# Three stages rearranged in a four-layer network kernel: scan normalisation, group norm and image loads

### What does this kernel compute?

```
x = x + spline(_gn(x))      # layer 0: cubic B-splines, weights per channel
x = x + relu(irfft(R * rfft(dct(_gn(x)))) + _gn(x) @ W.T + b)    # layer 1: 32 x 32 modes kept
x = x + scan(_gn(x))        # layer 2: for each of 256 rows, in order:
                            #   carry = relu(conv_row(row + carry) + b)   (5 taps along the row)
x = x + gelu(irfftn(K * rfftn(_gn(x))) + _gn(x) @ W + b)         # layer 3: 16 x 16 modes kept
```

### What does the change do?

In `scan`, each part of a block's normalisation is issued one row earlier; the part issued ahead of a block's last row belongs to the block after the next. Layers 1 and 3 lose their norm stage: its instructions go into `forward`, into VectorE's stream behind the statistics, into TensorE's at groups 13 to 15 and into ScalarE's at group 14; the products of the norm take PSUM bank 5, so five banks instead of six are left to the transposed tiles, and the first weights of `mix` are fetched during `forward`. The first 16 of a pair's 64 chunks are read into the upper half of `arena` during the preceding `inverse`, for the first pair beside the constants; they are not read again in the loading stage. The last pair's layers stand outside the loop.

```diff
--- before.py
+++ after.py
@@ -166,6 +166,9 @@
                 eng.wait_ge(c_cleared, 3)
                 for dst, src in block_loads:
                     eng.dma_start(dst, src).then_inc(c_loaded, 16)
+                for u in range(16):
+                    eng.dma_start(ARENA[:, 8192 + u * CH:8192 + (u + 1) * CH].rearrange("p (n f) -> p n f", f=P),
+                                  x_v[u]).then_inc(S("fetched_ahead"), 16)
                 eng.wait_ge(c_loaded, 16 * (len(const_loads) + len(block_loads)))
 
             @block.gpsimd
@@ -244,6 +247,14 @@
 
         LS = 8
 
+        AHEAD = [ARENA[:, 8192 + u * CH:8192 + (u + 1) * CH] for u in range(2 * LS)]
+
+        def fetch_ahead(eng, p):
+
+            for u in range(2 * LS):
+                eng.dma_start(AHEAD[u].rearrange("p (n f) -> p n f", f=P), x_v[p * (2 * NCH) + u])\
+                   .then_inc(S("fetched_ahead"), 16)
+
         def load_images(p):
 
             def it(t, u):
@@ -254,22 +265,35 @@
             with nc.Block() as block:
                 @block.sync
                 def _(eng):
-                    with eng.Fori(0, 2 * NCH // LS) as t:
+                    def fetch(t, u):
+                        eng.dma_start(slot[u].rearrange("p (n f) -> p n f", f=P), x_v[it(t, u)])\
+                           .then_inc(loaded[u], 16)
+
+                    for u in range(LS):
+                        fetch(2, u)
+                    with eng.Fori(3, 2 * NCH // LS) as t:
                         for u in range(LS):
                             eng.wait_ge(free, it(t, u) + 1)
-                            eng.dma_start(slot[u].rearrange("p (n f) -> p n f", f=P), x_v[it(t, u)])\
-                               .then_inc(loaded[u], 16)
+                            fetch(t, u)
 
                 @block.tensor
                 def _(eng):
-                    with eng.Fori(0, 2 * NCH // LS) as t:
+                    def turn(t, u, src):
+                        eng.wait_ge(free, it(t, u) + 1)
+                        stand_alone(eng)
+                        for n in range(NT):
+                            last = eng.transpose(PS[:, u, :].rearrange("p (f n) -> p n f", n=NT)[:, n, :],
+                                                 src[:, n * P:(n + 1) * P], ident[:, :])
+                        last.then_inc(turned, 1)
+
+                    eng.wait_ge(S("fetched_ahead"), (p + 1) * (2 * LS * 16))
+                    for t in range(2):
                         for u in range(LS):
-                            eng.wait_ge(loaded[u], (p * (2 * NCH // LS) + t + 1) * 16)
-                            eng.wait_ge(free, it(t, u) + 1)
-                            for n in range(NT):
-                                last = eng.transpose(PS[:, u, :].rearrange("p (f n) -> p n f", n=NT)[:, n, :],
-                                                     slot[u][:, n * P:(n + 1) * P], ident[:, :])
-                            last.then_inc(turned, 1)
+                            turn(t, u, AHEAD[t * LS + u])
+                    with eng.Fori(2, 2 * NCH // LS) as t:
+                        for u in range(LS):
+                            eng.wait_ge(loaded[u], (p * (2 * NCH // LS - 2) + t - 1) * 16)
+                            turn(t, u, slot[u])
 
                 @block.scalar
                 def _(eng):
@@ -315,101 +339,101 @@
 
             return p * 2 if layer == 1 else PAIRS * 2 + p
 
-        def fetch_weights(eng, p, layer, t):
+        def fetch_weights(eng, p, layer, i):
 
             pack = r_pack if layer == 1 else k_pack
-            for u in range(2):
-                i = t * 2 + u
-                if t:
-                    eng.wait_ge(S("mixed"), weight_uses(p, layer) * 2 + i - 1)
-                eng.dma_start(RT[u][:, 0:pack.shape[2]], pack[i]).then_inc(S(f"weights_{u}"), 16)
+            if i >= 2:
+                eng.wait_ge(S("mixed"), weight_uses(p, layer) * 2 + i - 1)
+            eng.dma_start(RT[i % 2][:, 0:pack.shape[2]], pack[i]).then_inc(S(f"weights_{i % 2}"), 16)
+
+        NORM_LINKS = {0: 13, 1: 12, 2: 11, 3: 12}
+
+        def norm_vector(eng, p, layer, sums):
+
+            DV = NORM_LINKS[layer]
+            nmm = 3 if layer in (1, 3) else 2
+            pe_done, act_done = S(f"norm_pe_{layer}"), S(f"norm_act_{layer}")
+            ch = Chain(eng, S(f"norm_chain_{layer}"), p * DV, alone=True)
+            for e in range(2):
+                ch.link(eng.bn_aggr(mv[:, 2 * e:2 * e + 2], stats[:, e * NCH * 6:(e + 1) * NCH * 6]))
+            eng.wait_ge(pe_done, p * nmm + 1)
+            ch.link(eng.tensor_copy(gmean, sums[0]))
+            ch.link(eng.tensor_tensor(dmean, mv[:, 0:4:2], gmean, ALU.subtract))
+            ch.link(eng.tensor_tensor(dsq, dmean, dmean, ALU.mult))
+            ch.link(eng.tensor_tensor(pvar, dsq, mv[:, 1:4:2], ALU.add))
+            eng.wait_ge(pe_done, p * nmm + 2)
+            ch.link(eng.tensor_scalar(geps, sums[1], EPS, None, ALU.add))
+            eng.wait_ge(act_done, p + 1)
+            ch.link(eng.reciprocal(nscale, gstd))
...
+        def norm_tensor(eng, p, layer, sums, n):
+
+            DV = NORM_LINKS[layer]
+            dch, pe_done = S(f"norm_chain_{layer}"), S(f"norm_pe_{layer}")
+            eng.wait_ge(dch, p * DV + (2, 6, 9)[n])
+            lhs, rhs = ((group, mv[:, 0:4:2]), (group, pvar), (wc, nshift))[n]
+            eng.matmul(sums[n], lhs[:, :], rhs, start=True, stop=True).then_inc(pe_done, 1)
+
+        def norm_scalar(eng, p, layer):
+
+            eng.wait_ge(S(f"norm_chain_{layer}"), p * NORM_LINKS[layer] + 7)
+            eng.activation(gstd, geps, ACT.Sqrt).then_inc(S(f"norm_act_{layer}"), 1)
 
         def norm(p, layer):
 
-            DV = {0: 13, 1: 12, 2: 11, 3: 12}[layer]
-            NMM = 3 if layer in (1, 3) else 2
-            dch, pe_done, act_done = S(f"norm_chain_{layer}"), S(f"norm_pe_{layer}"), S(f"norm_act_{layer}")
+            sums = [PS[:, n, 0:2] for n in range(2)]
...
-                        fetch_weights(eng, p, layer, 0)
...
-                        eng.memset(STAGE_B, 0.0)
...
+                    norm_vector(eng, p, layer, sums)
...
@@ -564,7 +588,8 @@
 
             NG = 16
             NT4 = 4 * NG
-            TB = 6
+            TB = 5
+            sums = [PS[:, 5, 8 * n:8 * n + 2] for n in range(3)]
             KM = MODE_K[layer]
             use = p if layer == 1 else PAIRS + p
             turned, tilec = S("turned_back"), S("tile_copied")
@@ -582,9 +607,9 @@
                 return t % 4 // 2 * 8 + t // 8
 
             with nc.Block() as block:
-                if layer == 3:
-                    @block.sync
-                    def _(eng):
+                @block.sync
+                def _(eng):
+                    if layer == 3:
                         for k in range(8):
                             for e in range(2):
                                 src = scanned[k * 8:(k + 1) * 8, :, ds(p * 2 + e, 1), :].rearrange(
@@ -592,6 +617,16 @@
                                 dst = X[:, e * HW + k * 4 * CH:e * HW + (k + 1) * 4 * CH]
                                 eng.dma_start(dst.rearrange("p (c n) -> p c n", c=8), src)\
                                    .then_inc(fetched[e * 8 + k], 16)
+                    eng.wait_ge(fold, (use + 1) * NG)
+                    fetch_weights(eng, p, layer, 0)
+                    eng.wait_ge(hfold, use * 2 + 2)
+                    fetch_weights(eng, p, layer, 1)
+
+                @block.gpsimd
+                def _(eng):
+                    eng.wait_ge(vturn, (use + 1) * 8)
+                    stand_alone(eng)
+                    eng.memset(STAGE_B, 0.0)
 
                 @block.vector
                 def _(eng):
@@ -599,7 +634,11 @@
                         at, cols = tile_columns(t)
                         if layer == 3 and t % 8 in (0, 2):
                             eng.wait_ge(fetched[piece(t)], (p + 1) * 16)
-                        eng.bn_stats(stats[:, at * 6:at * 6 + 6], X[:, cols])
+                        last = eng.bn_stats(stats[:, at * 6:at * 6 + 6], X[:, cols])
+                    last.then_inc(S("stats_done"), 1)
+                    eng.wait_ge(S("stats_done"), use + 1)
+                    stand_alone(eng)
+                    norm_vector(eng, p, layer, sums)
                     for b in range(1, 8, 2):
                         eng.wait_ge(vturn, use * 8 + b + 1)
                         eng.tensor_copy(SPEC_T[:, b * CH:(b + 1) * CH], PS[:, b, :]).then_inc(vt_d, 1)
@@ -626,7 +665,7 @@
                         if g >= 4:
                             eng.wait_ge(v_copied, use * (NG // 2) + g // 2 - 1)
                         rhs = TURN[g % 2].rearrange("p (e n f) -> p e n f", e=2, f=P)
-                        o = PS[:, TB + g // 2 % 2, g % 2 * 256:g % 2 * 256 + 256]
+                        o = PS[:, 6 + g // 2 % 2, g % 2 * 256:g % 2 * 256 + 256]
                         for q in range(Q):
                             for e in range(2):
```

(85 more changed lines are left out.)

### What did one profiled run look like?

One profiled execution on the slowest core, in us unless ns is written; L12 is line 12 of the kernel. 1 busy time (PEld: TensorE's weight loads), 2 busy tenths in 40 slices (PEclk: granted clock), 3 DMA queues, 4 the chain that ended last, 5 costly groups with the idle time before them and its releaser, 6 DMA issues. The chain is left out here.

```text
span 9314.1 us, 176409 instructions
## 1 busy us (share of the span) xinstructions
PE 7547.6 (81%) x65184; PEld 3617.8 (39%) x65184; DVE 6456.3 (69%) x9378; ACT 5532.2 (59%) x6368; POOL 620.5 (7%) x279
## 2 busy tenths in 40 slices
PE   5976986995897797697698699588888787778877
PEld 2243243243334224224324323333333555555555
DVE  6966976885896796696697688567766455555554
ACT  5943962981892693495297288177776444444444
POOL 0000000000000000000000000045554000000000
PEclk9988997997998898898899899799999898889988
DMA  6826844953871881783584485267777233444432
GB/s 193 213 69 215 217 113 157 227 124 138 235 172 59 267 207 48 243 216 86 194 222 116 158 225 138 115 226 249 245 244 250 105 108 116 155 155 154 145 132 105
DMA packets 751561, 1572.75 MB, mean 169 GB/s; under 512 B 59280, under 2 KB 322704, under 8 KB 715920
## 3 DMA queue, kind: packets, MB, share of 16 engines
q1 hardware_dynamic: 750736, 1561.70, 55.8%
HBM read 1024.60 MB, written 536.87 MB: 168 GB/s over the span
## 5 line engine op out<-in xcount | busy, mean ns | idle before, releaser
L511 ACT ACTIVATE arena<-arena,spline_knots 128x2048 f32<-128x2048 f32 x1536 | 2971.8, 1997 | 273.6 <-DVE arena L471 273.3
L528 PE MATMUL ps<-arena,spline_weights 128*32 128x512 f32 x24576 | 2746.3, 596 | 130.6 <-ACT arena L511 130.6
L471 DVE TENSOR_SCALAR arena<-arena,spline_knots 128x2048 f32<-128x2048 f32 x1536 | 2060.0, 1343 | 332.4 <-PE ps L528 181.9
L528 PEld LDWEIGHTS ps<-arena,spline_weights 128*32 128x32 f32 x24576 | 749.5, 111 | 2046.2 <-issue 1602.6
L1031 PE MATMUL ps<-images,w_taps 128*128 128x512 f32 x2048 | 943.5, 607 | 211.6 <-DVE images L1003 211.6
L1003 DVE SCALAR_TENSOR_TENSOR images<-ps,small,images 64x512 f32<-64x512 f32 x1024 | 767.9, 750 | 340.2 <-ACT images L956 194.3
L839 PE MATMUL ps<-images,wc_scaled 128*128 128x512 f32 x2048 | 962.2, 610 | 36.6 <-ACT arena L855 23.5
L602 DVE BATCH_NORM_STATS2 stats<-images 128x6 f32<-128x512 f32 x1024 | 615.5, 678 | 197.6 <-DMA images<-scanned 195.0
L679 ACT ACTIVATE arena<-ps 128x512 f32<-128x512 f32 x1024 | 532.4, 604 | 308.4 <-PE ps L620 308.2
L1031 PEld LDWEIGHTS ps<-images,w_taps 128*128 128x128 f32 x2048 | 367.0, 190 | 787.4 <-issue 666.8
L620 PE MATMUL ps<-ident,images 128*128 128x128 f32 x4096 | 524.6, 284 | 165.6 <-DMA images<-scanned 150.1
(11 more groups left out here) (118 smaller groups left out, 7278.7 us busy)
## 6 DMA issues: line engine op xcount, KB each, us to landing
arena<-turned_x SPq DMA_DIRECT2D x2048, 256.0 KB, 4.8
arena<-in_x SPq DMA_DIRECT2D x512, 256.0 KB, 4.4
turned_x<-images SPq DMA_DIRECT2D x128, 1024.0 KB, 7.4
mid<-images SPq DMA_DIRECT2D x32, 4096.0 KB, 27.6
images<-mid SPq DMA_DIRECT2D x64, 2048.0 KB, 14.4
scanned<-images SPq DMA_DIRECT2D x64, 2048.0 KB, 7.6
images<-scanned SPq DMA_DIRECT2D x128, 1024.0 KB, 11.8
out<-arena SPq DMA_DIRECT2D x512, 256.0 KB, 3.4
```

The source lines that it names most:

```text
L471: eng.tensor_scalar(SQ[n % 4], U4[i % 3], ktab[:, at + d:at + d + 1], ktab[:, at + 3 + d:at + 4 + d], ALU.max, ALU.min).then_inc(clamped, 1)
L511: eng.activation(SQ[n % 4], SQ[n % 4], ACT.Square, bias=ktab[:, at + 8 + d:at + 9 + d]).then_inc(squared, 1)
L528: last = eng.matmul(PS[q * C:(q + 1) * C, i % 4 * 2 + part, :], diag[:, at:at + C], SQ[n % 4][:, q * SC:(q + 1) * SC], start=(d == 0 and p ...
```

### How fast was the old version?

| quantity | value |
|---|---|
| time, median of 3 (lowest to highest) | 9317.86 us (9293.23 to 9320.37) |
| profiled execution: its own time, its span | 9315.69 us, 9314.1 us |
| TensorE, VectorE, ScalarE, GpSimd busy | 81%, 69%, 59%, 7% of the span |
| first pair: store to `mid` issued; first chunk of the next pair transposed | 764.61 us; 808.22 us |
| first pair, norm 1: first instruction; end of the last | 606.01 us; 613.35 us |
| last instruction of `forward` before it | ends at 605.72 us |
| layer 3, statistics in `forward` (L602), idle until data from `scanned`, all eight pairs | 195.0 us |
| scan, 6100 to 7100 us: VectorE (L1003) waits for the normalisation (L956) | 167.2 us in 59 waits |
| the same stretch: the normalisation waits for rows from `mid` | 54.5 us in 57 waits |

### Did it help?

The kernel needs nearly the same time, 0.46% more.

The changed kernel takes 9356.25 us (median; 9348.34 to 9369.73) against 9320.2 us (9293.23 to 9335.59) in the same set of runs: ratio 1.0046, 95% interval [1.0032, 1.0059]. It is slower by 36 us between the medians, 43 us by the ratio (30 to 55). The profiled execution took 9365.86 us, its span is 9364.2 us.

What follows compares the result with a forecast made beforehand. The scan was taken to be bound by a ring through the load, 20.9 us per block; 240 - 91 - 56 - 16 = +77 us gave 9395 us, between 9300 and 9460, slower at 0.75.

Steps and rivals of the forecast that it cites:

- The ring through the load: Scan: load, normalise, ReLU, add, store, next load close within one block, 20.9 us instead of 17.03, +240 us over about 62 blocks.
- The ring's longest term: Scan: a load lands 14.1 us after its issue behind a store, out of 20.9 us per block.
- late by 0.4 us: Scan before the change: a load with four rows to land already came about 0.4 us late; now it has three.
- The sum: Whole kernel: scan 240, loading -91, layer 1 norm -56, layer 3 norm -16, together +77 us.
- The price of VectorE's removed wait: Scan: VectorE's 2.81 us wait per block for the last normalisation goes, worth up to 64 x 2.8 = 180 us.
- the time of about 8975 us: Whole kernel: if the load lands early enough, the scan gains 180 us instead; chance of faster 0.12.
- Norm inside `forward` of layer 3, -16 us: Layer 3: TensorE would wait at group 13 for the last statistics, so only 2 us saved each, -16 us.
- Norm inside `forward` of layer 1, -56 us: Layer 1: norm stands alone about 7.3 us, 7.9 with the barrier; nearly all hidden inside forward, -56 us.
- Loading, -91 us: Loading at a pair's start: a quarter of 64 loads read beforehand saves about 11.4 us, eight times, -91 us.

### Why the direction was right and the loss half as large as forecast

The changed kernel is 36 us slower between the medians, 43 us by the ratio (1.0046, interval 1.0032 to 1.0059); forecast were 77 us. The main cause is the scan: with its order of normalisation alone put back, the kernel took 9124.9 us instead of 9356.3. That kernel's ratio to the one before is 0.9807 (0.9791 to 0.9823): the rest of the change gains 1.9%, about 180 us, and the new order of the scan costs about 225 us (231 between the medians, 223 by the two ratios), more than all that. From load to load a block of four rows took 20.83 us instead of 17.03, because each load now waited for the one before it: ScalarE normalises the first part of that load's rows ahead of the ReLU that finishes a block, and the next load is issued behind that block's store.

**The ring through the load: right.** The forecast said that the first part of a block's normalisation, placed ahead of the ReLU of the row before, would close a ring within one block: load, normalise, ReLU, add, store, next load, 20.9 us instead of 17.0, and so 240 us in all. The trace shows 20.83 us in one turn (14.30 to the landing, 2.08, 1.24, 2.35, 0.82 to the next load), 21.1 us on the mean, and the stage grew by 239.5 us. That the order makes the ring only together with the load's place behind the wait for the finished block and its store was shown by issuing the load ahead of the wait for the finished block: with the new order kept, the time fell to 9088.1 us and the block to 16.7 us.

**The ring's longest term, 14.1 us for a load to land behind a store: right.** It was carried over from a row of the kernel before and measured 14.3 us. The store ahead of it makes up part of it: issued 0.6 us behind a store, a 2 MB load took 14.3 to 14.5 us, and in the kernel before with the two issues exchanged, with hardly any store in flight, 10.6 us. With the load ahead it is the store that is late, 15.8 us instead of 6.3. The Trainium skill, page "DMA: Bandwidth & Descriptors", section "Queues, rings and completion order", says that each SDMA engine consumes the descriptors of a ring in order; these landings agree with it.

**That the load was already late by 0.4 us before the change: true of the row, but slack.** The idle time stood there and lay on no path. With the load issued earlier in the kernel before, the wait vanished and the time did not move (ratio 0.9998, 0.9989 to 1.0008). ScalarE then waited longer for VectorE. The sum did not use this lateness.

**The price of VectorE's removed wait, up to 180 us, and with it the time of about 8975 us: wrong.** VectorE waits 2.8 us per block for the last part of the normalisation, and the forecast held that the change would gain all of that if the load came in time. This was the upside and not part of the sum. With the parts moved so that the last ends a row earlier and the first starts no earlier, the wait went and the kernel took 9106.5 us, only 18 us less than with the old order. The transfers stand close behind: with the load issued ahead of the store as well, the block came down to 16.6 us and no further, and the time to 9079.5 us, 45 us below that of the old order. That the transfers are the bound and not the engines shows at the scan's beginning, where rows had been loaded ahead: there a block took 14.65 us. A wait of 2.8 us in a block of 17.0 us was worth 0.3 to 0.45 us.

**Norm inside `forward` of layer 3, -16 us: the mis-sized term.** The sum counted only 2 us saved per pair; the step that failed is "TensorE would wait at group 13 for the last statistics, hence for the last transfer". Norm and `forward` together fell by 44.1 us, 5.5 us per pair. TensorE did not wait: in the pair looked at, the aggregated statistics were ready at 7584.74 us, and TensorE reached the product that needs them at 7589.45 us; in the other seven pairs it came 2.9 to 4.7 us after them as well. VectorE was done with the last data before TensorE was done with the groups ahead of that product. A row of the kernel before would have told it: VectorE, done with the statistics, idle 17.18 us until TensorE had transposed the first piece of the spectrum. This term was 28 us off, and the traces' difference, 50.1 us, missed the sum by 27 us; the other misses nearly cancel.

**Norm inside `forward` of layer 1, -56 us: nearly right.** It was -45.0 us. The stage is gone from each pair, 7.6 us where the sum had 7.9, and `forward` grew by 2.0 us (628.0 to 643.8 us over eight), where the sum had 0.9.

**Loading, -91 us: right.** It was -97.6 us. The stage moves its bytes at 351 to 359 GB/s with the DMA engines busy 0.92 to 0.93 of the time, so a quarter of the reads, done during the preceding `inverse`, came off in full: `inverse`, which now has them beside it, took 852.2 us over the eight pairs and 851.8 us before. The first pair, whose reads stand beside the constants, gained 8.2 us, each other pair 12.8 us, where the sum had 11.4.

`mix` was not counted and fell by 9.2 us over sixteen; no run isolates why, nor the 7.6 us that the remaining stages grew.

### What carries over to other kernels?

Before a consumer is moved ahead, follow what stands behind it in its engine's stream: if something there feeds, over other engines, the issue of the consumer's own input, the move closes a ring, and its length can be added up from the rows before anything is built. The length of a wait is not the price of its removal: 2.8 us per block were worth 0.45 us at most here, since the transfers, 4 MB in 16.6 us, stood close behind a block of 17.06 us. Such a next bound is to be looked for before a wait is priced. And where a stage starts late for its data, look at its end as well, since the engine that finishes last decides whether something inserted there costs.

### What did the runs show that I had not expected?

A load and a store that ran together saved little over one after the other. With the load issued ahead of the store in the kernel before, where they hardly met, a 2 MB load took 10.6 us (9.8 us where no store was in flight at all) and a 2 MB store 6.3 us, 16.1 to 16.9 us in all. With the store issued 0.6 us ahead, both had landed 15.0 us after the first issue (0.6 + 14.4); with the load 0.66 us ahead, after 16.4 us (0.66 + 15.8).

TensorE's granted clock fell in the slower scan. Busy time by stretch over the scan, the kernel before and the changed one (the column ahead of the DMA share is the granted clock):

```profile
6061.00:7168.00 1107.00, 943.51 (x2048) 367.00 (x2048) 767.92 (x1024) 831.77 (x1536) 603.70 (x256) 0.99 0.71 238
```

```profile
5908.00:7256.00 1348.00, 1053.79 (x2048) 405.43 (x2048) 767.86 (x1024) 820.49 (x1536) 603.87 (x256) 0.89 0.58 196
```

It was 0.99, the upper of its two levels (2.4 GHz) nearly throughout, with pauses of 2.3 us in TensorE's work per block, and 0.89 with pauses of 4.5 us; the 2048 matmuls took 1053.8 us instead of 943.5. The 0.89 is a mean of both levels. Behind the pause that ended at 6508.56 us the clock stood at the lower one (1.2 GHz), then at the upper:

```profile
6508.40:6511.60 3.20, 3.04 (x4) 1.50 (x5) 0.00 (x0) 3.20 (x8) 2.35 (x1) 0.50 0.00 0
6511.80:6528.70 16.90, 12.99 (x29) 4.85 (x27) 12.00 (x16) 8.98 (x18) 7.08 (x3) 1.00 0.74 248
```

The ring does not run through TensorE: the lower clock came with the longer pauses and is not needed to explain the block, whose ring adds up to 20.8 us without it.
